# Self-attention and transformer of a Perceiver layer as one program per engine, batch by batch

**Profiler page.** How to read it: one execution, slowest core, us unless ns; L and a number is a source line. 1 busy time by engine, 2 the same in 40 slices (tenths; PEclk the granted TensorE clock), 3 DMA queues, 4 the chain that set the end, 5 groups by cost and what they waited for, 6 DMA issues and landing times. The chain is left out here.

```text
span 1113.4 us, 25515 instructions
## 1 busy us (share of the span) xinstructions
PE 1030.5 (93%) x8616; PEld 953.4 (86%) x8617; DVE 830.4 (75%) x3048; ACT 655.1 (59%) x1516; POOL 216.3 (19%) x259
## 2 busy tenths in 40 slices
PE   3899999999999999999999985867999999999977
PEld 3789999999999989999999985746788898989976
DVE  5897777796777796777787765558988889888642
ACT  4566565674566674656665562426676776767732
POOL 0111111111111110111111113900006203263222
PEclk9999999999999999999999996978999999999997
DMA  5000000000000000000000003400001000110001
GB/s 194 22 3 11 11 1 0 12 11 3 11 1 1 12 11 3 11 1 10 3 11 4 2 1 104 118 1 1 1 17 43 1 2 20 33 45 2 2 1 39
DMA packets 29455, 21.70 MB, mean 19 GB/s; under 512 B 13652, under 2 KB 26920, under 8 KB 29352
## 3 DMA queue, kind: packets, MB, share of 16 engines
q1 hardware_dynamic: 28368, 20.22, 6.1%
q10 hardware_dynamic: 984, 0.13, 0.1%
HBM read 19.23 MB, written 1.05 MB: 18 GB/s over the span
## 5 line engine op out<-in xcount | busy, mean ns | idle before, releaser
L260 PEld LDWEIGHTS pv_ps<-v,pt 128*128 128x128 f32 x1792 | 214.3, 191 | 8.4 <-issue 3.6
L260 PE MATMUL pv_ps<-v,pt 128*128 128x65 f32 x1792 | 214.8, 271 | 2.0 <-DVE o L693 1.9
L671 DVE CUSTOM_DVE_ANT_0 s_sb<-s_ps,pen,mstate 128x256 f32<-128x256 f32 (+1 forms) x512 | 199.9, 447 | 13.6 <-issue 10.7
L437 ACT ACTIVATE probs<-s_sb,mbias 128x256 f32<-128x256 f32 (+1 forms) x512 | 203.2, 470 | 0.1
L565 POOL TENSOR_TENSOR o<-o,alpha 128x260 f32<-128x260 f32 x128 | 85.5, 668 | 573.1 <-ACT alpha L431 573.1
L446 ACT ACTIVATE pt<-turn 128x512 f32<-128x512 f32 x128 | 76.3, 596 | 120.7 <-PE turn L247 108.5
L247 PE MATMUL turn<-ident,probs 128*128 128x128 f32 x896 | 123.5, 278 | 4.2 <-DVE ql L649 2.1
L247 PEld LDWEIGHTS turn<-ident,probs 128*128 128x128 f32 x896 | 98.3, 144 | 14.3 <-issue 2.6
L693 DVE TENSOR_TENSOR o<-o,pv_ps 128x260 f32<-128x260 f32 x128 | 54.0, 422 | 49.9 <-PE pv_ps L260 39.1
L236 PE MATMUL s_ps<-kh,qh 64*128 64x256 f32 (+1 forms) x512 | 79.1, 305 | 4.2 <-DVE kl L643 1.8
L643 DVE TENSOR_TENSOR kl<-proj,kh 128x512 fp32r<-128x512 f32 (+1 forms) x63 | 41.2, 655 | 51.4 <-ACT kh L424 51.1
(11 more groups left out here) (301 smaller groups left out, 2796.3 us busy)
## 6 DMA issues: line engine op xcount, KB each, us to landing
raw<-in_ctx SPq DMA_DIRECT2D x24, 128.0 KB, 2.1
f_wqkv_raw<-in_L_ffn_wqkv SPq DMA_DIRECT2D x6, 512.0 KB, 4.2
wkv_raw<-in_L_xattn_Wkv SPq DMA_DIRECT2D x2, 1024.0 KB, 8.1
f_w_raw<-in_L_ffn_w SPq DMA_DIRECT2D x8, 256.0 KB, 5.8
f_w_raw<-in_L_ffn_w SPq DMA_DIRECT2D x2, 640.0 KB
wq_raw<-in_L_xattn_Wq SPq DMA_DIRECT2D x1, 1024.0 KB, 8.1
wout_raw<-in_L_xattn_Wout SPq DMA_DIRECT2D x1, 1024.0 KB, 10.2
f_wo_raw<-in_L_ffn_wo SPq DMA_DIRECT2D x2, 512.0 KB, 5.2
```

Source lines behind the costliest of these rows:

```text
L260: last = pe.matmul(t.pv_ps[:, u, :], t.pt[g % 2][:, u, kt, :], t.v[:, kt, h, :], start=(kt == 0), stop=(kt == kts - 1))
L437: last = act.activation(t.probs[g % 2][:, u, 0:kts * P], t.s_sb[g % 2][:, u, 0:kts * P], ACT.Exp, bias=t.mbias[:, at:at + 1], scale=0.125)
L671: last = dve.tensor_tensor_reduce(out=t.s_sb[g % 2][:, u, 0:width], in0=t.s_ps[g % 2][:, u, 0:width], in1=t.pen[:, 0:width], scale=1.0, sc ...
```

**Old kernel.**

| what | value |
|---|---|
| time, median of 3 runs | 1114.54 us (1112.46 to 1114.59) |
| the profiled execution: its time, its span | 1115.23 us, 1113.4 us |
| TensorE (PE) busy | 1030.5 us (93%) |
| VectorE (DVE) busy | 830.4 us (75%) |
| ScalarE (ACT) busy | 655.1 us (59%) |
| GpSimd (POOL) busy | 216.3 us (19%) |
| mean granted TensorE clock, share of full | 0.968 |

**Task.**

```python
def norm(t): return (t - mean(t)) / sqrt(var(t) + 1e-5)
x = x + cross_attention(norm(ctx), norm(x), mask) @ Wout          # 16 heads of 64
z = norm(x)                                                       # the stage that the change rebuilds
Q, K, V = z @ Qw, z @ Kw, z @ Vw                                  # 256 x 256 weights
x = x + softmax(Q @ K.T / sqrt(256) + causal) @ V
y = norm(x)                                                       # start of the transformer
for l in range(2):
    q, k, v = split(shift(y) @ wqkv[l]); q, k = rotary(l2norm(q), l2norm(k))
    y = y + local_attention(q, k, v) @ wo[l]
    a, g = split(norm(shift(y)) @ w1[l] + b1[l]); y = y + (a * gelu(g)) @ w2[l] + b2[l]
return y
```

**Patch.** The border between self-attention and transformer goes: one block (`latent_stage`) holds both, and the engines' orders run from one into the other. The self-attention is done batch by batch, with the steps of neighbouring batches interleaved, Q and K projected for one batch (256 columns) at a time. The last part of the cross stage also loads and splits the three projection weights and normalises batches 0, 1 and 2; batch 3 is normalised at the start of the new block. The transformer's constants are set by GpSimd at the start of the block instead of by VectorE, and fewer weight pads are zeroed. The transformer's first normalisation is done in two parts, batch 0 while later batches are in the self-attention. Several buffers share memory with those of the cross stage. The diff is cut to the core; all steps of the self-attention keep their arithmetic.

```diff
+            for k, name in enumerate("QKV"):
+                sp.dma_start(t.late_raw[:, KC * k:KC * k + KC, :], args[f"L0_attn_{name}w"].rearrange("(k p) n -> p k n", p=P)
+                             ).then_inc(s["next_w_loaded"], 16)
...
+                    if kind is None and j == 3:
+                        next_weights_hi()
+                    if final and j == 2:
+                        next_deviations()
...
+            def next_weights_hi():
+                act.wait_ge(s["next_w_loaded"], 48)
+                act.activation(t.late[0][:], t.late_raw[:], ACT.Copy).then_inc(s["next_w_hi"], 1)
+
+            def next_deviations():
+                act.wait_ge(s["next_step"], 2)
+                act.activation(t.x_std[:, 0:TILES - QT], t.x_mv[:, 0:TILES - QT, 1], ACT.Ln, bias=t.eps[:]).then_inc(s["next_step"], 1)
+                act.wait_ge(s["next_step"], 3)
+                act.activation(t.x_rstd[:, 0:TILES - QT], t.x_std[:, 0:TILES - QT], ACT.Exp, scale=-0.5).then_inc(s["next_step"], 1)
...
+            def next_moments():
+                dve.wait_ge(s["x_added"], 2 * B)
+                for k in range(TILES - QT):
+                    last = dve.bn_stats(t.x_stats[:, k, :], t.x[:, k, :])
+                last.then_inc(s["next_step"], 1)
+                dve.wait_ge(s["next_step"], 1)
+                for k in range(TILES - QT):
+                    last = dve.bn_aggr(t.x_mv[:, k, :], t.x_stats[:, k, :])
+                last.then_inc(s["next_step"], 1)
+
+            def next_normed(b):
+                dve.wait_ge(s["next_step"], 4)
+                for k in range(QT * b, QT * b + QT):
+                    last = dve.tensor_scalar(t.raw[:, 1 + b, k % QT, :], t.x[:, k, :], t.x_mv[:, k, 0:1], t.x_rstd[:, k:k + 1],
+                                             ALU.subtract, ALU.mult)
+                last.then_inc(s["next_z"], 1)
 
...
+                        if j == 0:
+                            next_moments()
+                        elif j in (3, 5, 6):
+                            next_normed({3: 0, 5: 1, 6: 2}[j])
...
+                    dve.wait_ge(s["next_w_hi"], 1)
+                    dve.tensor_tensor(t.late[1][:], t.late_raw[:], t.late[0][:].bitcast(F32), ALU.subtract).then_inc(s["next_w"], 1)
...
-def attend_stage(nc, t, sems, ws, args):
...
+            sp.dma_start(t.causal[:], args["causal"]).then_inc(s["mid_mask"], 16)
+            for piece in weight_pieces(t, args, 0):
+                if piece[0] == "w2":
+                    sp.wait_ge(s["pads_zero"], 1)
+                load_piece(sp, s, piece)
...
+            pool.memset(t.zero[:], 0.0)
+            pool.memset(t.log8[:], math.log(8.0))
+            pool.memset(t.ones[:], 1.0)
+            pool.memset(t.mv_up[:], 0.0)
+            pool.memset(t.stats[:], 0.0)
...
+            for piece in weight_pieces(t, args, 0):
+                split_piece(pool, s, piece, 0)
+            pool.wait_ge(s["params_loaded"], 16 * PARAM_LOADS)
...
+            def mid_turn(b):
+                pe.wait_ge(s["next_z"], b + 1)
+                for kc in range(KC):
+                    for q in range(QT):
+                        last = pe.transpose(mid_turned_bank[b][:, kc * L + q * P:kc * L + (q + 1) * P],
+                                            mid_rows(b)[1][:, q, kc * P:(kc + 1) * P], t.ident[:])
+                last.then_inc(s["mid_turned"], 1)
...
+            def mid_project(b, w):
+                if w == 0:
+                    pe.wait_ge(s["mid_xt"], b + 1)
+                if b:
+                    pe.wait_ge(s["mid_qk"], 2 * b - 1 + w)
+                for m in range(KC):
+                    for kc in range(KC):
+                        last = split_product(pe, t.g[w][:, m * L:(m + 1) * L],
+                                             [part[:, KC * w + kc, m * P:(m + 1) * P] for part in t.late],
+                                             [x[:, kc, b * L:(b + 1) * L] for x in t.mid_xt], kc == 0, kc == KC - 1)
+                last.then_inc(s["mid_qk_done"], 1)
...
+            def mid_scores(b):
+                pe.wait_ge(s["mid_qk"], 2 * b + 2)
+                if b < 2:
+                    pe.wait_ge(s["mid_xt"], b + 3)
+                else:
+                    pe.wait_ge(s["mid_s_read"], b - 1)
+                q, k = t.mid_qk[b % 2]
+                for qt in range(QT):
+                    for kc in range(KC):
+                        last = split_product(pe, mid_s_bank[b % 2][:, qt * L:(qt + 1) * L], [x[:, kc, qt * P:(qt + 1) * P] for x in q],
+                                             [x[:, kc, :] for x in k], kc == 0, kc == KC - 1)
+                last.then_inc(s["mid_s_done"], 1)
+
...
+            def mid_weighted(b):
+                pe.wait_ge(s["mid_pt"], b + 1)
+                pe.wait_ge(s["mid_v"], b + 1)
+                if b:
+                    pe.wait_ge(s["mid_x"], b)
+                pt, v = t.mid_pt[b % 2], t.mid_v[b % 2]
+                pe.matmul(t.pv_bank[:, 0:D], pt[:, 0, :], v[:, 0, :], start=True, stop=True)
+                pe.matmul(t.pv_bank[:, D:2 * D], pt[:, 1, :], v[:, 0, :], start=True, stop=False)
+                pe.matmul(t.pv_bank[:, D:2 * D], pt[:, 2, :], v[:, 1, :], start=False, stop=True).then_inc(s["mid_pv_done"], 1)
+
+            pe.wait_ge(s["next_w"], 1)
+            mid_turn(0)
+            mid_turn(1)
+            mid_turn(2)
+            mid_project(0, 0)
+            mid_project(0, 1)
+            mid_turn(3)
+            mid_project(1, 0)
+            mid_project(1, 1)
+            mid_values(0)
+            mid_scores(0)
+            mid_project(2, 0)
+            mid_project(2, 1)
+            mid_values(1)
+            mid_scores(1)
+            mid_turn_probs(0)
+            mid_project(3, 0)
+            mid_project(3, 1)
+            mid_weighted(0)
+            mid_values(2)
+            mid_scores(2)
+            mid_turn_probs(1)
+            mid_values(3)
+            mid_scores(3)
+            mid_weighted(1)
+            mid_turn_probs(2)
+            mid_weighted(2)
+            mid_turn_probs(3)
+            turn_latents(0, t.g[0])
+            mid_weighted(3)
+            for T in range(0, UNITS + 3):
...
+            def mid_xt_hi(b):
+                act.wait_ge(s["mid_turned"], b + 1)
+                act.activation(t.mid_xt[0][:, :, b * L:(b + 1) * L], mid_turned_bank[b][:].rearrange("p (k n) -> p k n", k=KC), ACT.Copy
+                               ).then_inc(s["mid_xt_hi"], 1)
...
+            def mid_exponentials(b):
+                act.wait_ge(s["mid_bias"], b + 1)
+                for q in range(QT):
+                    at = QT * b + q
+                    last = act.activation(t.mid_p[b % 2][q][:], t.mid_p[b % 2][q][:], ACT.Exp, bias=t.mid_bias[:, at:at + 1],
+                                          scale=1.0 / 16.0, accum_out=t.mid_sum[:, at:at + 1])
+                last.then_inc(s["mid_p"], 1)
...
+            mid_xt_hi(0)
+            mid_deviation()
+            mid_xt_hi(1)
+            mid_xt_hi(2)
+            mid_qk_hi(0, 0)
...
+            act.wait_ge(s["constants_set"], 1)
+            first_deviations(1, slice(0, QT))
+            mid_exponentials(2)
+            mid_store_values(3)
+            mid_exponentials(3)
+            latents_hi(0, t.g[0])
+            first_deviations(2, slice(QT, TILES))
...
-            dve.memset(t.zero[:], 0.0)
-            dve.memset(t.log8[:], math.log(8.0))
-            dve.memset(t.ones[:], 1.0)
-            dve.memset(t.mv_up[:], 0.0)
-            dve.memset(t.wide[:], 0.0)
-            dve.memset(t.v[:, :, :, LDH:LDH + 1], 1.0)
-            for part in t.xt:
-                dve.memset(part[:].bitcast(F32), 0.0)
-            dve.memset(t.stats[:], 0.0).then_inc(s["constants_set"], 1)
...
+            def mid_maxima(b):
+                dve.wait_ge(s["mid_s_done"], b + 1)
+                if b == 0:
+                    dve.wait_ge(s["mid_mask"], 16)
+                elif b >= 2:
+                    dve.wait_ge(s["mid_t_done"], b - 1)
+                for q in range(QT):
+                    at = QT * b + q
+                    last = dve.tensor_tensor_reduce(
+                        out=t.mid_p[b % 2][q][:], in0=mid_s_bank[b % 2][:, q * L:(q + 1) * L], in1=t.causal[:, q, :], scale=1.0,
+                        scalar=-BIG, op0=ALU.add, op1=ALU.max, accum_out=t.mid_mx[:, at:at + 1])
+                last.then_inc(s["mid_s_read"], 1)
+                dve.wait_ge(s["mid_s_read"], b + 1)
+                dve.tensor_scalar(t.mid_bias[:, QT * b:QT * b + QT], t.mid_mx[:, QT * b:QT * b + QT], -1.0 / 16.0, None, ALU.mult
+                                  ).then_inc(s["mid_bias"], 1)
...
+            def mid_add(b):
+                dve.wait_ge(s["mid_p"], b + 1)
+                dve.reciprocal(t.mid_inv[:, QT * b:QT * b + QT], t.mid_sum[:, QT * b:QT * b + QT]).then_inc(s["mid_inverse"], 1)
...
+            mid_moments()
+            mid_xt_lo(0)
+            mid_xt_lo(1)
+            mid_normed()
```

(166 more changed lines are left out.)

232 lines of the change are left out of this document (49 added, 183 removed).

**After the run.** Faster: a run takes 2.3% less time than it did.

The kernel after takes 1089.47 us (median of 4 runs, 1087.49 to 1090.7) beside 1114.57 us before (4 runs): ratio 0.9771, 95% interval 0.9744 to 0.9799.

A forecast was written before the change was run, and what follows sets the result against it. TensorE was taken to bound the kernel (93% busy), except from 668 to 779 us, where chains through all engines and partly half clock set the end. 17 - 2 - 1 = 14 us less: 1100 us, range 1091 to 1108 us.

The forecast's parts named there:

- First border: Start of the self-attention: TensorE's 9.4 us wait for VectorE's normalisation mostly goes, a ramp of about 1.5 us stays; 8 us less.
- Second border: Self-attention to transformer: the chain from constants (733.0 us) to first projection (742.2 us) nearly all goes; 9 us less.
- I charge 2 us net for tail and stalls: Self-attention by batch: the last batch's tail, with little else for TensorE, and stalls add 2 us net.
- The new tail: End of the self-attention: last batch's scores, softmax, turn and weighted values leave TensorE little else; within the 2 us charge.
- I charge 1 us: End of the cross stage: VectorE's added moments of six tiles and their normalisation cost 1 us.
- The way to the other side: Self-attention: VectorE's fixed order starves TensorE to half clock, rotations wait for GpSimd's tables; about 1118 us; slower 0.04.

**Why the prediction was wrong.**

The direction and the main cause were right, the size was not: 14 us less were forecast, 25 us less were measured (1114.57 to 1089.47 us). The main cause is that TensorE, the engine that bounds the kernel, no longer stands idle at the two borders: its wait for the first normalised tiles fell from 9.4 to 0.9 us, and the 10.6 us between the last weighted values and the transformer's first projection fell to nothing (-0.35 us). That is 19.5 of the 24.5 us by which the spans of the profiled executions differ. In the new kernel with TensorE alone held back at the first border for 9.5 us, the time was 9.0 us longer (1098.5 us).

- **First border, 8 us forecast, 8.5 us measured: right.** With the normalisations and the split of the weights put back behind the border the kernel took 1097.2 us, 7.7 us more than with them ahead. Only 3.9 us of that are the longer wait. The self-attention grew by 6.0 us as well, since its VectorE then has 27.0 us of work instead of 22.0 us, and the cross stage ended 4.7 us earlier.
- **Second border, 9 us forecast, 11.0 us measured: right in kind, short by 2 us.** The sum began where the constants begin (733.0 us) and left out the 1.4 us from the last weighted values (731.6 us) to there, in which the sums were finished and the border passed. With only the first normalisation of batch 0 put back behind the self-attention, 5.6 us lay there again and the kernel took 1094.6 us.
- **"I charge 2 us net for tail and stalls": this step failed.** The self-attention did not get 2 us longer but 6.55 us shorter, 41.80 to 35.25 us. The charge set the new order's stalls against the gap in the old tail and came to 2 us more; TensorE's clock was in neither. In the kernel before, the old tail (the softmax's end and the weighted values) had waits of 3.3 us, and the longest of them, 2.8 us, dropped TensorE's clock to half: the last 8.5 us ran at a mean of 0.67. I had read the idle time of that stage and not its clock, which was 0.82 over all of it. In the old kernel with useless turns of the identity in its first wait and in this one, the same last stretch took 5.7 us at a clock of 1.00, the self-attention 39.3 us, and the kernel 1110.9 us beside 1113.6 us: 2.75 us of the 6.55 us are shown to be the clock at the end. The Trainium skill, "TensorE: Matmul & The Clock Gate", section "What's actually happening", says that the engine's clock has two states, 1.2 and 2.4 GHz, set by how busy it has been; this trace agrees, with a granted clock of 0.50 behind the wait of 9.4 us and 1.00 in the same first 4.4 us once that wait was filled.
- **The other 4.0 us, from 39.3 to 35.25 us, are mostly waits.** At the start of the self-attention TensorE waited 2.2 us in the filled old kernel and 0.5 us in the new one; in the softmax it was held 3.7 us by waits (2.4 us of them filled), and 1.9 us in the new one. Whether the order by batch did this, or the work moved ahead of the border, was not parted by a run.
- **The clock behind the first wait was worth little before the change, and more after it.** In the old order, filling the wait of 9.4 us shortened the self-attention up to its first turned probabilities by 0.2 us (28.70 to 28.50 us), though its first 4.4 us then ran at full instead of half clock: VectorE set the pace there, TensorE only waited longer for it (2.0 us instead of 0.7 us), and ran at half clock for 3.4 us behind that wait as before. In the new kernel with TensorE alone held back for 9.5 us, the self-attention took 38.0 us instead of 35.25 us, 3.5 us of it at half clock. Without the work ahead VectorE set the pace again: the self-attention took 41.3 us with the clock falling, and 41.0 us with its waits filled and the clock at 1.00.
- **The new tail was there, and small.** The last two batches' weighted values wait 1.2 and 0.7 us for the turned probabilities. The 2 us charged were fair for these alone; what was missing is the 3.3 us of waits and the half clock of the old tail that they replace.
- **"I charge 1 us" for the extra VectorE work in the cross stage: fair at equal clock, low in this profile.** The last matmul of that stage ended 3.3 us later (680.33 to 683.61 us). In two other kernels with the same cross stage it ended at 681.5 and 680.1 us, and in four without the work ahead at 678.5 to 679.9 us. Much of the spread goes with the clock: in the last 40 us of the stage TensorE was at half clock for 17 us in the kernel after and 10 us before. Among those with some 7 us at half clock the stage ended at 680.1 us with the extra work and at 678.5 to 679.2 us without it, which leaves about 1.2 us for the work, from one execution on one side and three on the other. VectorE's normalisations of two tiles take 1.1 us each time and stand between two batches of score maxima. Why the clock stayed low for longer in some executions is open.
- **From the first projection on, 1.7 us were gained** (371.2 to 369.5 us), which the sum did not hold. No run isolates it.
- **The way to the other side, in which VectorE's fixed order starves TensorE, did not happen.** It reckoned with some 31 us of VectorE's work in the self-attention; there were 22.0 us. TensorE is busy for 32.8 of 35.3 us, and the tables of GpSimd were not waited for. The new softmax does wait for VectorE's biases, at most 2.3 us at a time and 6 us in all, but TensorE has another batch's products in that time.

The range failed with the step on the self-attention and the 2 us at the second border together. With 6.55 us less in place of 2 us more, the sum would have been 17 + 6.55 - 1 = 22.5 us less, a time of about 1092 us, just inside the range; with the second border's 2 us it would have been about 1090 us.

**What to carry to other kernels.**

An idle stretch of the bounding TensorE costs its length, and then part of the stage behind it where that stage is paced by TensorE's own products: read the granted clock of the stages next to a gap along with the gap, small gaps inside a stage too. Here a gap of 2.8 us cost 2.75 us more behind it, while one of 9.4 us cost 0.2 us more, since VectorE set the pace there. Filling a gap with useless products tests this cheaply before anything is rebuilt, if the profile is then cut at milestones: the total of a stage can change elsewhere by luck of timing, as it did by 4.5 us here. When work is moved ahead of a border, count what it frees in the stage that it leaves: here that was 6.0 us of self-attention against 3.9 us of wait.

**What was not expected of the hardware.**

- Seventy useless turns in the wait of 9.4 us held the clock at 1.00 through it, and the clock still fell to 0.50 for 3.4 us, 4.6 us into the self-attention, where TensorE had waited 0.8, 0.2 and 2.0 us. The kernel's median was 0.26% lower (0.08 to 0.44%), but the profile puts only 0.2 us of that run's gain behind the filled wait.
- The same cross stage ended up to 3.5 us apart in three profiled executions, with TensorE at half clock for 7 to 17 of its last 40 us.
- A VectorE operation on two elements per partition took 0.25 to 2.43 us while GpSimd split weights. Eight normalisations of 128x256 took 5.9 us in all where GpSimd zeroed weight pads beside them, though their median is 0.40 us: the time is in a few long ones, the longest 1.54 us. Seven without that took 2.4 us.

```profile
L1029 DVE TENSOR_SCALAR a_z<-x,a_mv,a_rstd 128x256 f32<-128x256 f32 x8 | 5.9, 807 | 0.0
L1029 DVE TENSOR_SCALAR a_z<-x,a_mv,a_rstd x8: 396/402/1540, 685.1 to 690.6; 128x256 f32<-128x256 f32 x8
...
L1927 DVE TENSOR_SCALAR f_y<-x,f_mv_first,f_rstd 128x256 f32<-128x256 f32 x7 | 2.4, 404 | 0.1
```

  The second line gives the shortest, median and longest in ns. The Trainium skill, "SBUF — State Buffer", section "Who interferes with whom", says that VectorE and GpSimd share a pair of ports, that operations such as tensor_scalar can take it, and that whoever issues first has it for the whole instruction; these rows agree, most clearly the bias of 2.43 us, which ended at 721.9 us with the GpSimd operation that had begun 0.5 us before it.
